# First attention of a four-block kernel: turned scores by a second matmul, with the negated maxima added by selector matmuls

### What is the reference?

```python
h = jnp.concatenate([x, latents], axis=1)
q = (latents @ q_w + q_b).reshape(b, k_len, NH, DH)
kv = (h @ kv_w + kv_b).reshape(b, p + k_len, NH, DH, 2)
kmat, v = (kv[..., 0], kv[..., 1])
attn = jnp.einsum('bkhd,bnhd->bhkn', q, kmat) / DH
...
attn = jnp.where(full_mask[:, None, None, :], attn, -jnp.inf)
attn = jax.nn.softmax(attn.astype(jnp.float32), axis=-1).astype(q.dtype)
attn_out = jnp.einsum('bhkn,bnhd->bkhd', attn, v).reshape(b, k_len, H)
attn_out = attn_out @ out_w + out_b + residual
```

### What was edited?

Only the first attention changes. `max` computes the same scores, the first half's going round all four banks, and VectorE writes the negated maxima and subtracts nothing. A new stage `turn0` transposes all maxima of the tile (one 128x128 block) on TensorE, and ScalarE copies them to SBUF. `exp` computes the scores a second time with the keys on the partitions, sixteen matmuls a half, and adds the negated maxima with sixteen matmuls whose stationary operand is one column of the identity, broadcast. The second half starts after both exp pairs of the first. The maxima tile is zeroed at the start.

The diff, with the coded lists and one changed condition left out:

```diff
+MAXIMA_TURNED = (0,)
+
+
 def attention(layer):
 
-    return [(f"{name}{layer}", p) for name, ps in (("max", 2), ("exp", 2), ("value", 2), ("out", 1)) for p in range(ps)]
+    return [(f"{name}{layer}", p) for name, ps in (("max", 2), ("turn", int(layer in MAXIMA_TURNED)), ("exp", 2), ("value", 2), ("out", 1))
+            for p in range(ps)]
...
-USES = {"fold_weights": 2, "q0": 1, "k0": 2, "v0": 2, "out0": 1, "zturn": 2, "up": 1, "down": 1, "cturn": 2, "fk": 1, "l2k": 1, "fr": 1, "l2v": 2, "fv": 1,
+USES = {"fold_weights": 2, "turn0": 1, "q0": 1, "k0": 2, "v0": 2, "out0": 1, "zturn": 2, "up": 1, "down": 1, "cturn": 2, "fk": 1, "l2k": 1, "fr": 1, "l2v": 2, "fv": 1,
         "x2turn": 1, "l2s": 1, "l2p": 1, "l2o": 2, "k3": 1, "x3turn": 1, "q3": 1, "out1": 2}
...
@@ -339,6 +343,7 @@
 
         pt = [[[halves[t] for halves in part] for t in range(TILES)] for part in (ptA, ptC)]
         rc = (a3, c3)
+        mt = [[x[:, 1, 0:P] for x in layer] for layer in rc]
         oA = (tA, tC)
 
         def norm_pair(name, shape):
@@ -567,9 +572,18 @@
             def max_scores(layer, a, p, t):
 
                 four = score_banks(layer)
+                if layer == 0 and p == 0:
+                    for i in range(2):
+                        for k in range(2):
+                            for r in range(4):
+                                last = into(four[r][:, (2 * i + k) * P:(2 * i + k + 1) * P], qz[t][group(r), k, i, :, :],
+                                            kT[t][group(r), k, i, :], i + k == 0, i + k == 2)
+                                if i and k and r % 2:
+                                    last.then_inc(a_ps, 1)
+                    return
                 for j in range(2):
                     if p == 1:
-                        pe.wait_ge(*((s_ok[0], 2 * a + j + 1) if layer == 0 else (a_rd, t * 4 + j + 1)))
+                        pe.wait_ge(*((a_mx, 4 * a + j + 1) if layer == 0 else (a_rd, t * 4 + j + 1)))
                     for i in range(2):
                         b = 2 * p + i
                         for k in range(2 - layer):
@@ -582,15 +596,44 @@
                                                 kz3[t][group(r), b, :, :], i == 0, i == 1)
                     last.then_inc(a_ps, 1)
 
+            def turn_maxima(layer, a, t):
+
+                k = SLOT[f"turn{layer}", 0, t]
+                if k >= FIRST_FREE:
+                    pe.wait_ge(*spare(k))
+                pe.wait_ge(a_mx, 4 * a + 4)
+                nc.tensor.transpose(bank(k)[:, 0:P], mx[:, :, :].rearrange("p r g -> p (r g)"), ident).then_inc(full(k)[0], 1)
+
+            def less_maxima(four, layer, p, t):
+
+                for j in range(4):
+                    for r in range(4):
+                        c = 32 * r + 4 * p + j
+                        last = into(four[r][:, j * P:(j + 1) * P], ident[group(r), c:c + 1].broadcast_to([32, P]), mt[layer][t][group(r), :],
+                                    False, j == 3)
+                        if j == 3 and r % 2:
+                            last.then_inc(e_ps, 1)
+
+            def keyed_scores(a, p, t):
+
+                four = score_banks(0)
+                if p == 0:
+                    pe.wait_ge(*read(SLOT["turn0", 0, t]))
+                else:
+                    pe.wait_ge(e_sb, 4 * a + 2)
+                for j in range(4):
+                    for r in range(4):
+                        into(four[r][:, j * P:(j + 1) * P], kT[t][group(r), j % 2, 2 * p + j // 2, :], qz[t][group(r), j % 2, 2 * p + j // 2, :, :],
+                             j == 0, False)
+                less_maxima(four, 0, p, t)
+
             def turn_scores(layer, a, p, t):
 
                 four = score_banks(layer)
                 for j in range(2):
-                    pe.wait_ge(s_ok[p], 2 * a + j + 1)
+                    pe.wait_ge(s_ok[p], 2 * t + j + 1)
                     if p == 1:
                         pe.wait_ge(e_sb, 4 * a + j + 1)
-                    elif layer == 0:
-                        pe.wait_ge(s_ok[1], 2 * a + j + 1)
                     else:
                         pe.wait_ge(a_rd, t * 4 + 2 + j + 1)
                     for r in (2 * j, 2 * j + 1):
...
@@ -712,8 +755,10 @@
                         if a:
                             pe.wait_ge(o_sb, 2 * a)
                     max_scores(0, a, i, t)
+                elif name == "turn0":
+                    turn_maxima(0, TURN[0, t], t)
                 elif name == "exp0":
-                    turn_scores(0, TURN[0, t], i, t)
+                    keyed_scores(TURN[0, t], i, t)
                 elif name == "value0":
                     pe.wait_ge(e_sb, 4 * TURN[0, t] + 3 + i)
                     pe.wait_ge(*read(SLOT["v0", 0, t]))
@@ -1023,6 +1068,10 @@
                             last = A(v0[t][:, 2 * j + b, :, :].rearrange("p g (v c) -> p g v c", c=W0)[:, :, 0:3:2, :],
                                      kn(bank(k + j))[:, b, :].rearrange("p (g v c) -> p g v c", v=2, c=W0), ACT.Copy)
                         last.then_inc(read(k + j)[0], 2)
+                elif name == "turn0":
+                    k = SLOT[name, i, t]
+                    act.wait_ge(*full(k))
+                    A(mt[0][t], bank(k)[:, 0:P], ACT.Copy).then_inc(read(k)[0], 2)
                 elif name == "exp0":
                     act.wait_ge(m0_ok, t * 2 + 2)
                     weights(0, TURN[0, t], i, t)
@@ -1226,6 +1275,7 @@
                 G.memset(mk[t][:, :], 0.0)
                 G.memset(late[t][:, :, :, :], -MASKED)
                 G.memset(v3[t][:, :, :, :, :], 0.0)
+            G.memset(mx[:, :, :], 0.0)
             G.memset(eps[:, 0:2], 1e-6)
             G.memset(eps[:, 2:4], 1e-5)
             G.memset(power[:, :], -0.5).then_inc(set_pool, 2)
@@ -1254,11 +1304,11 @@
                         dve.wait_ge(a_rd, t * 4 + 2 * p + j + 1)
                     src, less = (u.rearrange("p r (g s) -> p r g s", g=g) for u in (src, less))
                     greatest = mx[:, pair, g * p:g * p + g]
-                    V.tensor_reduce(greatest, src, AXX, ALU.max).then_inc(a_mx, 1)
-                    if (layer, p, j) not in POOL_SUBTRACTS:
+                    V.tensor_reduce(greatest, src, AXX, ALU.max, negate=layer in MAXIMA_TURNED).then_inc(a_mx, 1)
+                    if layer not in MAXIMA_TURNED and (layer, p, j) not in POOL_SUBTRACTS:
                         dve.wait_ge(a_mx, 4 * a + 2 * p + j + 1)
                         if j and (layer, p, 0) in POOL_SUBTRACTS:
-                            dve.wait_ge(s_ok[p], 2 * a + 1)
+                            dve.wait_ge(s_ok[p], 2 * t + 1)
                         V.tensor_tensor(less, src, greatest.unsqueeze(3).broadcast_to([P, 2, g, 512 // g]), ALU.subtract).then_inc(s_ok[p], 1)
 
             def divide(layer, a, p, t):
```

More of the change, by code:

```diff
@@ L111 @@
     "PE": (
-        "AAAAWAaAAAAaWAAaAAAaAAAaAaBaBaBaBBBaBaBBBaBBBBABaBBBBBaBBBBBBaBBaBBBBBBaaBaWBbKbbBbKbbKbbbCbbbbCbbbC"
-        "bCbbbbCkbbbCbCbbbCbCbbkbbbCbbCkcCcccCcCcCccCccCcccccccCbc"
+        "AAAAWAAaAAAAaWAAaAAAaAAAaaAaBaBaBaBBBaBaBBBaBBBBABaBBBBBaBBBBBBaBBaBBBBBBaaBaWBbKbbBbKbbKbbbCbbbbCbb"
+        "bCbCbbbbCkbbbCbCbbbCbCbbkbbbCbbCkcCcccCcCcCccCccCcccccccCbc"
     ),
     "DVE": (
-        "AAAAAAWAWaAAAaAAaaaAAaaAAAAABBaBBaBBaaBaBBBBBBBBBBBaaBaBBBBBBBBBaBBBBBBaaaBWBbbBbbKbbbCKbbbbbKCbbCbb"
-        "bbCbbbbbCbbCbbkbCbCbbCkCbbbbbkbCcCccccCccCcCcCCccccCccccc"
+        "AAAAAAAWAWaAAAaAAaaaAAaaaAAAAABBaBBaBBaaBaBBBBBBBBBBBaaBaBBBBBBBBBaBBBBBBaaaBWBbbBbbKbbbCKbbbbbKCbbC"
+        "bbbbCbbbbbCbbCbbkbCbCbbCkCbbbbbkbCcCccccCccCcCcCCccccCccccc"
     ),
     "ACT": (
-        "AAAWWaAAAAAaAAAaaAAaAAAaBAaBABBAaaaaBBBBBBBBBBBaBBBBBBBBaBBBBBaaBaaBBBBBaaBbWbKbKbbbKbBBbbbCbbbbbbbC"
-        "bCbCbbbCbbkbbbCbbCbCbbbCkbbCbkCbCccccCcCccCcccccCCccCcccc"
+        "AAAWWaAAAAAAaAAAaaAAaAAAaaBAaBABBAaaaaBBBBBBBBBBBaBBBBBBBBaBBBBBaaBaaBBBBBaaBbWbKbKbbbKbBBbbbCbbbbbb"
+        "bCbCbCbbbCbbkbbbCbbCbCbbbCkbbCbkCbCccccCcCccCcccccCCccCcccc"
     ),
     "POOL": (
-        "AAAAaAaAAAaAAAAAWWaAaAAAAAaaBaBBaBBaBaBBaBBBBBBBaBBBBaBBBBBBaBaBBBBaBaBaBBbBBbKBWbbbbCbKbbbbkbKbbbbC"
-        "bbbCbbbCbbbbCbbCCbCbbbCkbbCkbbccbCccCcccCCcccccCcCcCcccCc"
+        "AAAAaAAaAAAaAAAAAWWaAaaAAAAAaaBaBBaBBaBaBBaBBBBBBBaBBBBaBBBBBBaBaBBBBaBaBaBBbBBbKBWbbbbCbKbbbbkbKbbb"
+        "bCbbbCbbbCbbbbCbbCCbCbbbCkbbCkbbccbCccCcccCCcccccCcCcCcccCc"
     ),
     "SP": (
-        "aAaBaaABaWaABAABAAAaWBaABaBAAAaAAAaBAaWaAABBABaBBBBBBBBbBbBBaBbBBKBBCabbBbaBCBbBbaKaBCBbbBBBbbCbbbbB"
-        "bbbbbbKbbbCbCkbbbbbCCCbccCbccCccbkkCccCbCccccCbccbCcCccCc"
+        "aAaBaaABaaWaABAAABAAAaWBaABaBAAAaAAAaBAaWaAABBABaBBBBBBBBbBbBBaBbBBKBBCabbBbaBCBbBbaKaBCBbbBBBbbCbbb"
+        "bBbbbbbbKbbbCbCkbbbbbCCCbccCbccCccbkkCccCbCccccCbccbCcCccCc"
     ),
 }
-USES = {"fold_weights": 2, "q0": 1, "k0": 2, "v0": 2, "out0": 1, "zturn": 2, "up": 1, "down": 1, "cturn": 2, "fk": 1, "l2k": 1, "fr": 1, "l2v": 2, "fv": 1,
```

(3 more changed lines are left out.)

### Where does the old version spend its time?

How to read it: one execution, slowest core, us unless ns; L and a number is a source line. 1 busy time by engine, 2 the same in 40 slices (tenths; PEclk the granted TensorE clock), 3 DMA queues, 4 the chain that set the end, 5 groups by cost and what they waited for, 6 DMA issues and landing times.

```text
span 262.9 us, 4254 instructions; the slowest of 8 cores (256.9 to 262.9 us)
## 1 busy us (share of the span) xinstructions
PE 222.3 (85%) x1690; PEld 169.3 (64%) x1690; DVE 161.6 (61%) x319; ACT 81.7 (31%) x182; POOL 68.9 (26%) x75
## 2 busy tenths in 40 slices
PE   6499889979967988867999799966997769985869
PEld 6367676758857757645788458844566559653747
DVE  2114936205485870688476655898865994349985
ACT  2052272353146115231311234712122406320410
POOL 7000050100012133146301421346611440105412
PEclk9689689979997999997999779998899979997799
DMA  5899991000004004873000003685000000000011
GB/s 110 233 312 320 302 291 31 0 2 0 2 0 160 5 0 52 111 121 38 0 0 4 1 0 40 81 116 85 0 4 0 1 0 0 5 0 0 0 42 40
DMA packets 9699, 16.50 MB, mean 63 GB/s; under 512 B 2768, under 2 KB 7632, under 8 KB 9168
## 3 DMA queue, kind: packets, MB, share of 16 engines
q1 hardware_dynamic: 9264, 15.38, 25.4%
q10 hardware_dynamic: 416, 0.85, 1.6%
HBM read 11.51 MB, written 0.52 MB: 46 GB/s over the span
## 4 chain that ended last, share of the span: by engine, by line
PE 28%; DVE 14%; POOL 4%; issue 3%; DMA 1%; ACT 1%; SPq 0%; DVEq 0%; ACTq 0%
PE pw L539 6%; PE pw L546 4%; PE pw L565 3%; POOL region L1201 3%; DVE region L1250 3%; PE pw L881 3%; PE pw L750 3%; PE pw L533 3%; DVE mx L1257 2%; DVE region L1449 2%; PE pw L647 2%; DMA region<-region 1%; PE pw L598 1%; PE pw L671 1%; PE pw L552 1%
## 5 line engine op out<-in xcount | busy, mean ns | idle before, releaser
L1201 POOL TENSOR_TENSOR region<-region 128x512 f32<-128x512 f32 x16 | 22.7, 1423 | 22.4 <-DVE region L1449 21.9
L539 PE MATMUL pw<-region,wb 128*128 128x256 f32 x96 | 24.6, 406 | 3.9 <-DVE region L1304 3.1
L565 PE MATMUL pw<-region 128*32 128x64 f32 (+2 forms) x448 | 20.4, 273 | 4.7 <-DVE region L1250 3.4
L533 PE MATMUL pw<-idle 128*128 128x256 f32 x90 | 23.4, 404 | 1.1 <-ACT region L1041 1.1
L539 PEld LDWEIGHTS pw<-region,wb 128*128 128x128 f32 x96 | 18.4, 199 | 8.2 <-DVE region L1304 3.5
L565 PEld LDWEIGHTS pw<-region 128*32 128x32 f32 (+1 forms) x448 | 16.2, 149 | 9.3 <-DVE region L1250 4.6
L598 PE MATMUL pw<-wa,region 128*128 128x128 f32 x128 | 19.4, 312 | 2.2 <-DVE region L1250 1.0
L533 PEld LDWEIGHTS pw<-idle 128*128 128x128 f32 x90 | 17.5, 200 | 5.3 <-ACT region L1041 1.5
L598 PEld LDWEIGHTS pw<-wa,region 128*128 128x128 f32 x128 | 17.6, 165 | 4.6 <-issue 4.3
L1449 DVE TENSOR_TENSOR_SCAN region<-pw,region 128x256 f32<-128x256 f32 x32 | 19.9, 666 | 0.0
L1267 DVE RECIPROCAL region<-pw 128x256 f32<-128x256 f32 x8 | 14.0, 1750 | 9.1 <-PE pw L565 9.1
(11 more groups left out here) (174 smaller groups left out, 387.9 us busy)
## 6 DMA issues: line engine op xcount, KB each, us to landing
region<-region SPq DMA_DIRECT2D x32, 128.0 KB, 3.8
wb<-in_wb SPq DMA_DIRECT2D x1, 2240.0 KB, 16.7
wb<-in_wb SPq DMA_DIRECT2D x1, 2112.0 KB, 22.6
wb<-in_wb SPq DMA_DIRECT2D x1, 1152.0 KB, 25.3
region<-in_nat SPq DMA_DIRECT2D x1, 1024.0 KB, 4.9
wa<-in_wa SPq DMA_DIRECT2D x1, 824.0 KB, 12.0
rows<-in_rows SPq DMA_DIRECT2D x1, 640.0 KB, 11.5
hT<-in_h ACTq DMA_DIRECT2D x1, 512.0 KB, 9.6
```

The lines of the kernel that those rows point to most:

```text
L533: mm(bank(k)[:, 0:C], idle[:, 2:2 + P], idle[:, 2:2 + C], start=True, stop=True)
L539: last = mm(out[:, m, :], weight(k)[:, m * P:(m + 1) * P], rhs(k), start=(k == 0), stop=(k == 1))
L565: return mm(out, lhs, rhs, start=first, stop=last, skip_group_check=True)
L1201: G.tensor_tensor(ab[t][i % 4][:, :, :, :], st[t][i % 2][:, :, :, :], r, ALU.mult).then_inc(pd_ok[t], 1)
```

### What were the times without the change?

| | |
|---|---|
| measured times | 264.34 us median of 3 runs (260.38 to 265.15) |
| profiled execution, span of the slowest core | 262.9 us |
| spans of the eight cores | 256.9 to 262.9 us, granted clock 0.916 to 0.941 |
| TensorE matmul busy | 222.3 us (85%) |
| VectorE busy | 161.6 us (61%) |
| ScalarE busy, GpSimd busy | 81.7 us (31%), 68.9 us (26%) |
| first attention, VectorE reductions (L1257) | 9.7 us, x8, mean 1218 ns |
| window 22 to 34 us (tile 0's maxima) | TensorE busy 10.67 of 12.00 us, granted clock 0.77 |
| window 70 to 80 us (tile 1's) | TensorE busy 6.88 of 10.00 us, VectorE 7.98, granted clock 0.99 |

### Did it help?

New time over old: 1.0344, so slower.

The changed kernel takes 272.01 us (median of 4 runs, 270.59 to 273.07); the kernel before, measured beside it, 264.14 us. The ratio is 1.0344, with a 95% interval of 1.0288 to 1.04: slower by about 9 us, or by 7.9 us if the two medians are compared directly. Medians in us are over all runs of a kernel, while ratios and their intervals leave out runs in which the cores of a die ran at a lower clock than the others.

The account below looks back on a forecast made before the run. The prediction took the kernel to be bound, where the change acts, by a chain passing from engine to engine with little to hide it. It summed 264.3 + 5 + 4 - 1 to 272.5 us, range 266.5 to 278.

Parts of the forecast that it names:

- Removing the subtractions would gain almost nothing in tile 0: Tile 0, before exp: four subtractions look like 4.9 us off the path, but exp waited for ScalarE's query copy.
- Tile 0 loses about 5 us: Tile 0's attention: exp starts near 39, its halves no longer overlap, value matmuls start near 46 instead of 40.41.
- TensorE gains 4 us of work: Exp stages, both tiles: score and selector matmuls replace transposes, about 3.4 us a half against 2.4, some 4 us in all.
- Tile 1 loses about 4 us: Tile 1: maxima transpose waits 2 us before the down projection, exp delays later work; mixing matmuls move from 83.91 to near 88.
- Later slack returns 1 us: After the delays in the two tiles: later slack may give back 1 us.
- The sum: Whole kernel: 264.3 + 5 + 4 - 1, given as 272.5 us.
- The other side, 259 us by better overlap: Each tile's attention: better overlap, early full-clock query copy, shorter VectorE work save 3 us; chance of over 2% faster 0.07.

### Why was the prediction right, and where its terms missed?

The forecast was 272.5 us (266.5 to 278), slower; measured were 272.01 us, a ratio of 1.0344.

**The main cause.** The change takes four subtractions of 1.22 us a tile from VectorE, and gives the attention a chain between TensorE and ScalarE that has more handovers and no overlap, with the new stage in two places where it stops other work. Those two places are the larger part of the loss. With both mended (the turned maxima copied ahead of the other tile's queries on ScalarE, and the down projection done ahead of the transpose of the maxima on TensorE) the kernel took 265.52 us, a ratio of 1.0126: 2.2 of the 3.4 percentage points lost are back, uncertain by some 0.8 points. Each place costs its wait, 2.19 us in tile 0 and 1.99 us in tile 1 on the profiled core. Behind it comes a lower clock of TensorE: in tile 1 on all eight cores, where the down projection took 5.10 to 5.41 us instead of 3.72, in tile 0 on most. One by one the places gave 1.25 and 0.98 points; each of these is uncertain by about a point, so the split between them is rough. What the other 1.3 points are is in part argued. The order that goes round all four banks and waits for both exp pairs, put alone into the kernel before, costs 1.0101, which is near them in size. But the matmuls added also cost time, for with the selectors left out of the changed kernel it took 266.88 us, 1.7 points less, and the subtractions saved give some back; no run takes these three apart with both places mended.

**Removing the subtractions would gain almost nothing in tile 0.** Right for this order of the lists. Before, the last subtraction ended at 33.15 us, TensorE's query matmuls for the other tile at about 34, and exp waited for ScalarE's copy of those queries (34.16 to about 36 us), not for VectorE. After the change the turned maxima queue behind the same copy: they were ready at 35.9 us, or 34.7 when 1.18 us are taken off, by which the profiled core began its first scores later than that of the kernel before; foreseen near 35.5. With the copy of the turned maxima put first the kernel took 268.68 us, and with both places mended exp of tile 0 started 1.10 us earlier than before the change, counted from the first scores.

**Tile 0 loses about 5 us.** Right in size: with the same 1.18 us taken off, exp started at 38.0 us (foreseen near 39) and the value matmuls at 46.0 (foreseen near 46), 5.58 us later than before. The new order round the banks ends the overlap as foreseen: the second exp group waited 3.95 us for TensorE, where it had waited 0.15. But part of that wait is clock. With both places mended the same turns ran at the full clock on the profiled core, the group waited 2.21 us, and the first exp to the value matmuls took 5.95 us, against 7.98 in the changed kernel and 4.44 before. So of the 3.54 us lost behind the first exp about 1.5 are lost overlap and added work, and about 2.0 are the low clock, which the forecast did not have.

**TensorE gains 4 us of work.** Near for the stages it is about, for reasons that offset each other, and wrong for TensorE as a whole. Repeated scores and selectors took 12.1 us of TensorE where the transposes had taken 9.7, and the transposes of the maxima 0.9 more: 3.3 us. The estimate took 1.72 us for 16 score matmuls (32 records) from matmuls that go through the banks by pairs; going round four banks the same number took 1.17 us at the full clock, and in the half of tile 1 at the full clock scores and selectors took 1.17 and 1.07 us, not 3.4. What kept tile 0's sum near the forecast is the clock: at 1.2 GHz they took 2.09 and 1.93 us. So two misses offset each other there, and the forecast had thought only of a faster clock, not of a slower one. Left out was that the scores for the maxima get cheaper, from 8.3 to 5.8 us, partly because the first half's now go round all four banks; TensorE's total is 222.4 us against 222.3.

**Tile 1 loses about 4 us.** Near in size, by another path than the one foreseen. Counted from the second half's scores, the mixing matmuls came 3.64 us later. The wait for the last reductions was 1.99 us, foreseen at 2; that the down projection behind it would take 5.16 instead of 3.72 us, because the clock had fallen, was not foreseen. The forecast put the rest of the loss on exp of the first half, which would hold up ScalarE's copies and the second half's scores. Exp did end near the 84 us foreseen (89.0, less 4.5 for the later start of the second half's scores), but the scores behind it waited for it 0.41 us only, and 2.87 of the 3.64 us were there already at the next stage's transposes, which wait for the layer norm behind the down projection and not for exp. With the projection ahead of the transpose of the maxima the kernel took 269.52 us, and the projection 3.72 us again; then the second half's scores did wait 1.37 us for exp, so the cause that the forecast named was there, behind a longer one.

**Later slack returns 1 us.** Too small a term, but of the right sign. Between tile 0's values and tile 1's second scores 2.2 us came back in the two profiles: the first up projection took 3.69 instead of 5.38 us, and the first half's scores 1.17 instead of 1.72 us. Past the mixing matmuls another 1.5 us came back; which of it belongs to the change and which to the core and the run that were profiled was not settled.

**The sum.** 264.3 + 5 + 4 - 1 is 272.3, not 272.5 us. The two profiles give 5.6 + 3.6 for the tiles, 1.2 for the later start and 3.7 back, 6.7 us in all, where the medians differ by 7.9 us. That the forecast came within half a microsecond is in part luck: the slowdown, its two places and the lost overlap were foreseen, while the prices of the matmuls, the fall of the clock and the slack were each off and offset each other.

**The other side, 259 us by better overlap,** did not come about: both maxima passes ran without a subtraction, but the 5 us that VectorE saved a tile did not bring exp forward, since the copy and the transpose stood where they did.

### What carries over to other kernels?

Before work is taken from an engine, find what really released the next step: here a copy for the other tile on ScalarE ended last, so 4.9 us less on VectorE were worth nothing until that copy was moved, and about 1.1 us then. A small new stage in fixed in-order lists costs by its place: a copy of 0.3 us put behind one of 1.9 us, and a matmul of 0.45 us that waits ahead of a projection of 3.7 us, made about two thirds of this loss, more than the two waits themselves with TensorE's clock low behind them. And where matmuls pack well only when they go round all banks, price the lost handover by pairs together with the packing.

### What did the hardware show that was not expected?

- Matmuls on 32 rows, 128 columns, 32-bit: 32 records took 1.17 us when four row groups came by turns and 1.72 us when two did, both in stretches at the full clock; at 1.2 GHz 32 records in turns of four took 2.09 us, and 16 in turns of two took 2.08 us. Row group and bank change together in all of these, so no run tells which of the two matters. The Trainium skill, page "TensorE: Matmul & The Clock Gate", section "Part 3: Packing small matmuls — row/col tiling", says that matmuls whose operands lie in distinct groups of 32 rows run at the same time; the trace agrees, with 1.17 against 1.72 us.
- A short wait can cost more than itself. After 1.99 us of idle TensorE the granted clock of the next 5 us was 0.70, and the 16 records of the down projection took 5.16 us instead of 3.72; the eight cores show 5.10 to 5.41, and with the wait taken away they took 3.72 us again. The same page, in its section "What's actually happening", says that the array's clock stands at half unless recent activity releases it; the trace of the down projection agrees, with 0.70 behind the idle 1.99 us.
- The turns of TensorE and ScalarE in tile 0 do not by themselves fix the clock: it was 0.51 in the changed kernel (TensorE 5.45 us busy of 8.00, after an idle stretch of 2.19 us) and 0.99 with both places mended (5.30 of 8.00, with no idle stretch before it, but one of 2.57 us inside). With the repeated scores worked by pairs of banks it was 0.50 for 11.50 us in which TensorE was never idle. What decides it is not shown here.
- ScalarE's table load before exp (1.28 us) started only when the scores were there, at 85.31 us, though ScalarE had been idle for 6.65 us. It stood in the chain before as well (75.92 to 77.20 us).
